# Gated attention: squares of the queries split from those of the keys, and one ScalarE operation per head over two PSUM banks

## The edit

Two pieces of ScalarE's work are altered. The projection signals a new semaphore, q_ready, after the last matmul of the tile's first bank (the queries); ScalarE squares the four query heads after that signal, and waits for proj_ready, the end of the tile's whole projection, only ahead of the two keys. And take, which had one operation per bank and head (256 elements in a partition, four in all), now has one per head over both banks (512 elements, two in all). Its semaphore rises once where it rose twice, and the waits on it are renumbered.

```diff
@@ project(h, i), TensorE
+                    if bank == 0:
+                        last.then_inc(s["q_ready"], 1)
                 last.then_inc(s["proj_ready"], 1)
@@ values(u, r), TensorE
-                    pe.wait_ge(s["cat_taken0"], 2 * u + 2)
+                    pe.wait_ge(s["cat_taken0"], u + 1)
                 else:
-                    pe.wait_ge(s["cat_taken1"], 2 * u)
+                    pe.wait_ge(s["cat_taken1"], u)
@@ squares(h, i), ScalarE
-                act.wait_ge(s["proj_ready"], n + 1)
+                act.wait_ge(s["q_ready"], n + 1)
...
                 for j in range(6):
                     bank = PROJ + 2 * (i % 2) + j // 4
+                    if j == 4:
+                        act.wait_ge(s["proj_ready"], n + 1)
                     last = nc.scalar.activation(square[:, i % 2, j, :], ps[:, bank, ...], ACT.Square,
                                                 scale=float(HD) ** -0.5, accum_out=sumsq[:, i % 2, j:j + 1])
@@ take(u, r), ScalarE
-                for j in range(2):
-                    act.wait_ge(s["pv_ready"], 4 * u + 2 * r + j + 1)
-                    dst = y16[:, r].rearrange("p h (q b s) -> p b q h s", q=4, b=2)[:, j]
-                    src = ps[:, cat_bank(u, r) + j, :].rearrange("p (q h s) -> p q h s", q=4, h=HPG)
-                    for h in range(HPG):
-                        kind, head = u // 2 % 2, HPG * (u // 4 * 2 + r) + h
-                        last = nc.scalar.activation(dst[:, :, h, :], src[:, :, h, :], ACT.Copy, scale=r_smooth[...])
-                    last.then_inc(s[f"cat_taken{r}"], 1)
+                act.wait_ge(s["pv_ready"], 4 * u + 2 * r + 2)
+                both = ps[:, cat_bank(u, r):cat_bank(u, r) + 2, :].rearrange("p b (q h s) -> p b q h s", q=4, h=HPG)
+                for h in range(HPG):
+                    kind, head = u // 2 % 2, HPG * (u // 4 * 2 + r) + h
+                    last = nc.scalar.activation(y16[:, r, h, :].rearrange("p (q b s) -> p b q s", q=4, b=2),
+                                                both[:, :, :, h, :], ACT.Copy, scale=r_smooth[...])
+                last.then_inc(s[f"cat_taken{r}"], 1)
@@ quantise(u, r), VectorE
-                dve.wait_ge(s[f"cat_taken{r}"], 2 * u + 2)
+                dve.wait_ge(s[f"cat_taken{r}"], u + 1)
```

More of the change, by code:

```diff
@@ L156, in gated_attention @@
                  "w_in", "wp_in", "wt_summed", "wt_centred", "wt_hi_done", "wt_lo_done", "wp_hi_done", "wp_lo_done",
-                 "proj_ready", "sq_done", "rstd_step", "rstd_ready", "normed", "v_copied", "tq_ready", "tk_ready",
+                 "q_ready", "proj_ready", "sq_done", "rstd_step", "rstd_ready", "normed", "v_copied", "tq_ready", "tk_ready",
                  "tq_copied", "tk_copied", "scores_ready", "max_done", "shifted", "exp_done", "total_done",
@@ L444, in take @@
                     act.wait_ge(s["catq_ready"], 2 * (u - 1) + r + 1)
-                for j in range(2):
-                    act.wait_ge(s["pv_ready"], 4 * u + 2 * r + j + 1)
-                    dst = y16[:, r].rearrange("p h (q b s) -> p b q h s", q=4, b=2)[:, j]
-                    src = ps[:, cat_bank(u, r) + j, :].rearrange("p (q h s) -> p q h s", q=4, h=HPG)
-                    for h in range(HPG):
-                        kind, head = u // 2 % 2, HPG * (u // 4 * 2 + r) + h
-                        last = nc.scalar.activation(dst[:, :, h, :], src[:, :, h, :], ACT.Copy, scale=r_smooth[:, kind, head:head + 1])
-                    last.then_inc(s[f"cat_taken{r}"], 1)
+                act.wait_ge(s["pv_ready"], 4 * u + 2 * r + 2)
+                both = ps[:, cat_bank(u, r):cat_bank(u, r) + 2, :].rearrange("p b (q h s) -> p b q h s", q=4, h=HPG)
+                for h in range(HPG):
+                    kind, head = u // 2 % 2, HPG * (u // 4 * 2 + r) + h
+                    last = nc.scalar.activation(y16[:, r, h, :].rearrange("p (q b s) -> p b q s", q=4, b=2), both[:, :, :, h, :],
+                                                ACT.Copy, scale=r_smooth[:, kind, head:head + 1])
+                last.then_inc(s[f"cat_taken{r}"], 1)
             def exponent(u, r):
```

## The computation

```python
def _L0_xattn_ref(hidden_states, cond, ...):
    ln_out = _ln(hidden_states, ln_w, ln_b)
    q = _fp8_linear_pertensor(ln_out, wq, wq_scale, q_in_scale).reshape(b, s, g, hpg, d)
    q = _ln(q, qln_w, qln_b)                      # a norm over each head's 128 numbers
    k = _fp8_linear_pertensor(ln_out, wk, ...);  k = _ln(k, kln_w, kln_b)
    v = _fp8_linear_pertensor(ln_out, wv, ...)
    core = _gqa(q, k, v).reshape(b, s, nh * d)    # scores, softmax, values
    qx = ...; kx, vx = jnp.split(einsum(cond, w_kv_x), 2); xout = _gqa(qx, kx, vx)
    cat = jnp.concatenate([core, xout], axis=-1)
    catq = _div_clamp_fp8(cat, proj_smooth)       # divide per column, clip, bf16, fp8
    return jnp.einsum('bsi,oi->bso', catq, wproj) * (proj_in_scale * proj_w_scale)
...
x = x + jnp.tanh(g_xattn[0]) * _L0_xattn_ref(...)
```

## The kernel as it stood

| what | value |
|---|---|
| median of 3 runs | 946.53 us (935.7 to 946.65) |
| span of the profiled execution | 928.5 us |
| TensorE busy | 826.8 us, 89% |
| VectorE busy | 701.3 us, 76% |
| ScalarE busy | 541.4 us, 58% |
| GpSimd busy | 334.9 us, 36% |
| first and last transpose of normalised tiles | 33.3 us, 400.8 us |
| granted TensorE clock in those slices | 8 or 9 tenths of full speed |

### Its profile

How to read it: one execution, slowest core, us unless ns; L and a number is a source line. 1 busy time by engine, 2 the same in 40 slices (tenths; PEclk the granted TensorE clock), 3 DMA queues, 4 the chain that set the end, 5 groups by cost and what they waited for, 6 DMA issues and landing times. The chain is left out here.

```text
span 928.5 us, 16800 instructions
## 1 busy us (share of the span) xinstructions
PE 826.8 (89%) x6132; PEld 666.2 (72%) x6132; DVE 701.3 (76%) x1061; ACT 541.4 (58%) x1580; POOL 334.9 (36%) x477
## 2 busy tenths in 40 slices
PE   1579989998999999978899999999899997999998
PEld 1467778778877887866687888887555554888886
DVE  7798999989998899788566555556788986566643
ACT  5767777777877787752453333333677774333432
POOL 1234444434443444342421222330376543032420
PEclk8789999999999999989899999999999997999999
DMA  4101010101010100005412333330200002111001
GB/s 162 46 2 68 2 69 2 70 1 70 1 69 1 69 2 24 1 1 178 139 62 82 102 112 119 119 82 10 69 2 1 2 2 68 35 35 62 5 1 46
DMA packets 13708, 46.31 MB, mean 50 GB/s; under 512 B 1952, under 2 KB 5376, under 8 KB 11328
## 3 DMA queue, kind: packets, MB, share of 16 engines
q1 hardware_dynamic: 13488, 45.27, 14.3%
q10 hardware_dynamic: 144, 0.03, 0.0%
HBM read 44.12 MB, written 1.18 MB: 49 GB/s over the span
## 5 line engine op out<-in xcount | busy, mean ns | idle before, releaser
L418 ACT ACTIVATE square<-ps 128x128 bf16<-128x128 f32 x384 | 100.3, 286 | 30.2 <-PE ps L242 30.1
L1357 POOL TENSOR_TENSOR moe_w_lo<-moe_w_all,moe_w_hi 128x384 fp32r<-128x384 f32 x48 | 56.2, 1204 | 122.1 <-ACT moe_w_hi L1467 122.1
L242 PE MATMUL ps<-wt_hi,xq 128*128 128x512 f32 (+1 forms) x256 | 88.0, 361 | 11.4 <-DVE wt_lo L650 10.7
L575 POOL TENSOR_TENSOR rstd<-rstd,half_neg 128x6 f32<-128x6 f32 x64 | 94.4, 1475 | 5.0
L580 POOL TENSOR_TENSOR probs<-probs,total 128x512 f32<-128x512 f32 x32 | 45.5, 1422 | 117.5 <-DVE total L696 117.5
L1976 ACT ACTIVATE ca_probs<-ps 128x512 f32<-128x512 f32 x128 | 69.5, 595 | 27.8 <-PE ps L1890 26.6
L1483 ACT CAST moe_in_hi<-moe_inner 128x512 fp32r<-128x512 f32 x48 | 29.8, 621 | 93.4 <-DVE moe_inner L1564 93.4
L418 ACT ACTIVATION_READ_ACCUMULATOR square<-ps 128x1 f32 x384 | 83.4, 218 | 0.0
L242 PE MATMUL ps<-wt_lo,xq 128*128 128x512 f32 (+1 forms) x256 | 83.2, 346 | 0.0
L668 DVE TENSOR_TENSOR qn<-ps,rstd 128x768 f32<-128x768 f32 x64 | 60.4, 952 | 28.5 <-POOL rstd L575 28.4
L1396 PE MATMUL ps<-moe_hT_hi,moe_w_hi 128*128 128x512 f32 x192 | 75.8, 395 | 5.0 <-POOL moe_w_lo L1357 4.4
(11 more groups left out here) (240 smaller groups left out, 2426.2 us busy)
## 6 DMA issues: line engine op xcount, KB each, us to landing
moe_w_all<-in_experts SPq DMA_DIRECT2D x8, 1152.0 KB, 7.4
w_in<-in_wt SPq DMA_DIRECT2D x8, 1024.0 KB, 5.7
moe_shares<-route_rows SPq DMA_DIRECT2D x14, 384.0 KB, 3.6
wp_in<-in_wp SPq DMA_DIRECT2D x8, 512.0 KB, 3.5
moe_shares<-route_rows SPq DMA_DIRECT2D x14, 256.0 KB, 4.0
ffn_codes<-in_codes SPq DMA_DIRECT2D x8, 384.0 KB, 3.2
ffn_w_scales<-in_code_scales SPq DMA_DIRECT2D x8, 384.0 KB, 3.7
moe_shares<-route_rows SPq DMA_DIRECT2D x14, 128.0 KB, 3.7
```

What stands on the lines that cost most here:

```text
L242: last = mm(ps[:, first + bank, col:col + width], left[:, c, tokens], w[:, c, wcol:wcol + width], start=(j == 0), stop=(j == len(steps) - 1))
L418: last = nc.scalar.activation(square[:, i % 2, j, :], ps[:, bank, (j % 4) * P:(j % 4) * P + P], ACT.Square, scale=float(HD) ** -0.5, accum ...
L575: nc.gpsimd.tensor_tensor(rstd[:, i % 2, :], rstd[:, i % 2, :], k.half_neg[:, 0:6], ALU.pow).then_inc(s["rstd_ready"], 1)
L1357: last = nc.gpsimd.tensor_tensor(w_lo[:, b, cols], w_all[:, b, cols], w_hi[:, b, cols].bitcast(F32), ALU.subtract)
```

## Timing with the edit

| | before | after |
|---|---|---|
| median | 946.58 us (932.92 to 946.85, 6 runs) | 911.81 us (909.87 to 912.29, 6 runs) |
| span of the profiled execution | 928.5 us | 910.2 us |
| last transpose of a normalised tile | 400.8 us | 383.3 us |

The account below looks back on a forecast made before the run. TensorE and VectorE, nearly full in the attention, were held up by one chain per tile: projection, squares, 1/std, normalise, transpose. Terms of 13, 2 and 1 us less 4 gave 12 us: 934 us, between 922 and 946 us.

Parts of the forecast that it names:

- The first tile: First tile of each attention unit: early squares save an estimated 0.8 us a unit over 16 units, 13 us.
- 1.1 us at best: Squares in a unit's beginning: at best they end 0.6 us after the projection instead of 1.7 us.
- this collision: GpSimd's 1/std falls on VectorE's rounding to fp8 and stretches it; 3% more time over 410 us would be 12 us.
- a lower granted clock: TensorE's granted clock sinks as its pauses vanish; alternative to the collision, 3% more time over 410 us would be 12 us.
- The later tiles and the take: Third and fourth tiles, behind the long output product: 2 us; shorter take, perhaps 0.3 us of 1.57 us, mostly off-path: 1 us.
- The ceiling: VectorE's 28.4 us of waiting for 1/std in the attention caps the gain; all 28 us would give 918 us.
- less 4 that VectorE's order gives back: Attention: 4 us taken off the 16 us because VectorE's fixed order returns some of the gain in later waits.

## Looking back

### Why the direction was right and the gain too small

**The main cause.** At the head of each unit TensorE stood still until VectorE had normalised the unit's first tile, and starting four of the six squares one PSUM bank earlier shortened that wait. The forecast named this wait and the chain that ends it: projection, squares on ScalarE, 1/std on GpSimd, normalise on VectorE, transpose. With the early squares and the old take the attention ended 16.2 us earlier, of the 17.5 us of the whole change; with the shorter take alone, 0.2 us earlier.

The 17.5 us can be added up on the 12 units 3 to 14 of 0 to 15, from the first projection of unit 3 to that of unit 15. The busy time of each engine in this stretch, first the kernel before, then the kernel after (PEclk is the granted clock as a share of 2.4 GHz):

```profile
core 0: us, PE busy (x) PEld busy (x) DVE busy (x) ACT busy (x) POOL busy (x), PEclk, DMA share, GB/s
96.71:379.46 282.75, 256.55 (x2450) 225.43 (x2449) 257.44 (x371) 216.07 (x873) 124.39 (x120) 0.98 0.09 31
97.12:362.37 265.25, 252.89 (x2450) 221.44 (x2448) 258.42 (x372) 208.38 (x826) 124.50 (x121) 1.00 0.09 33
```

TensorE's waits for the normalise in the same stretches, before and after (us in total, times, longest us):

```profile
PE ps L251 <- DVE qn L668: 21.4, 12, 2.2
PE ps L253 <- DVE qn L672: 9.0, 12, 1.5
```

TensorE's idle time fell by 13.8 us (26.2 to 12.4 us), 13.0 us of it ahead of the first tile (21.4 to 8.4 us; the other 0.6 us of the second line are the third tile's). Its busy time for as many matmuls fell by 3.7 us; that goes with the clock, see below.

**The first tile: forecast 13 us.** The forecast took 0.8 us a unit on 16 units; measured were 1.08 us a unit on these 12, 13.0 us. That both come to 13 is in part luck, because the way there was not as forecast. With the early squares on the first tile alone, and the shorter take, the 12 units took 14.8 us less. From the end of the first tile's projection to its first transpose, mean of these 12 units in the trace:

| step | before | after |
|---|---|---|
| squares end after the projection | 1.69 us | 0.75 us |
| ScalarE to GpSimd | 0.08 us | 0.08 us |
| the two GpSimd operations of 1/std | 2.59 us | 1.82 us |
| VectorE starts the normalise after them | 0.03 us | 0.67 us |
| normalise, and on to the transpose | 1.02 us | 1.01 us |
| projection to first transpose, in all | 5.41 us | 4.33 us |

The squares gave 0.94 us a unit, within what the forecast allowed (0.8 us expected, 1.1 us at best). The GpSimd step, which the forecast held constant, became 0.77 us shorter; this term was missing from the sum. Not all of it could be used: VectorE, which goes through its work in a fixed order, still had the rounding of another result in front of it and took back 0.64 us. In all 12 units of the kernel after it goes from that rounding into the normalise without a pause, and in nine of them 1/std had been ready 0.7 us or more before.

What the shorter GpSimd step was worth can be estimated from these traces, unit by unit. Had it kept the length it had in the same unit of the kernel before, 1/std would have come after VectorE's rounding in nine units (not quite the same nine), by 0.35 to 0.54 us, 4.0 us in all. By this estimate 4 us of the 13.0 us are GpSimd's and 9 us are the squares'; the squares' lead was 11.3 us (12 times 0.94), so VectorE's order took back some 2.3 us of it.

**Why GpSimd became faster.** Its work did not change; what VectorE does meanwhile did. The timeline of a unit's beginning in the kernel before:

```profile
263.55 0.28 ACT L418 ACTIVATE square<-ps 128x128 bf16<-128x128 f32 x1 [0.94 <-PE ps L242]
...
265.19 1.23 DVE L101 TENSOR_TENSOR catq<-scaled,power 128x1024 fp32r<-128x1024 bf16 x1
265.28 1.19 POOL L571 TENSOR_TENSOR rstd<-sumsq,eps 128x6 f32<-128x6 f32 x1 [2.06 <-ACT square L418]
...
266.55 1.32 POOL L575 TENSOR_TENSOR rstd<-rstd,half_neg 128x6 f32<-128x6 f32 x1
```

An addition over 6 columns takes 1.19 us here and ends at 266.47 us, 0.05 us after the last operation of VectorE's rounding (L101, two inputs in SBUF, 1.23 us). So it was in all ten cases of this trace in which the addition started during L101 with more than 0.2 us of it left: it ended 0.05 to 0.06 us after L101. The power that follows (L575) took 2.30 to 2.31 us in the six cases in which it started 0.1 us into L101, and 1.32 us at its shortest. In the kernel after, in the same place of a unit, the addition takes 0.23 us, because the squares end earlier and it runs ahead of L101 (it starts at 255.65 us, L101 at 256.60 us); the power then takes 1.77 us. No run took L101 away from GpSimd's pair, so the cause rests on these coincidences. The view of the tile rstd, all 64 tiles, in the kernel before:

```profile
L571 POOL TENSOR_TENSOR rstd<-sumsq,eps x64: 189/199/1193, 30.4 to 397.3; 128x6 f32<-128x6 f32 x64
L575 POOL TENSOR_TENSOR rstd<-rstd,half_neg x64: 1318/1321/2307, 30.9 to 397.6; 128x6 f32<-128x6 f32 x64
```

Both operations stretch by up to 1.0 us over their median. The Trainium skill, SBUF — State Buffer, section "SBUF: two separate sides", says that a VectorE operation with two SBUF inputs and a GpSimd operation that reads SBUF exclude each other for the whole operation, whichever starts first. This trace agrees where VectorE started first: the addition ended 0.05 us after L101. It does not agree where GpSimd started first: in the kernel after, nine operations L101 began while GpSimd's power was running and took 1.22 to 1.23 us, as they all did.

The forecast had named this collision as a danger that the change would bring. It was there before, and it moved: at the first tiles GpSimd's pair became shorter (2.59 to 1.82 us), at the second and third it became longer (1.59 to 2.02 us and 1.85 to 2.21 us). There it cost little, since VectorE came to the normalise 0.6 and 1.7 us (means) after 1/std was ready.

It also explains a part of what the cut of VectorE's rounding gave the kernel before, where two operations were shortened but not L101, and the attention ended 12.4 us earlier: GpSimd's pair took 2.15 us instead of 2.59 us at the first tiles, 5.3 us over the 12 units, and TensorE's idle time there fell by 5.2 us (21.4 to 16.2 us). Some 3 us more are the half-clock stretches, which were gone; the remaining 4 us were not traced. VectorE's work was on the path before the change too, in part by way of GpSimd.

**The clock went the other way.** The forecast named a lower granted clock as a danger once TensorE's pauses vanish. It rose. In the kernel before three stretches of 3.4 us at 1.2 GHz lie between 100 us and the end of the attention's transposes (at 199, 294 and 318 us), after the change none; its next one begins at 395.8 us, behind them. Their price can be read from two units of the kernel before with the same work, the ninth and the thirteenth:

```profile
core 0: us, PE busy (x) PEld busy (x) DVE busy (x) ACT busy (x) POOL busy (x), PEclk, DMA share, GB/s
215.47:238.13 22.66, 20.08 (x211) 18.19 (x209) 20.69 (x30) 17.94 (x73) 10.41 (x10) 1.00 0.19 71
309.69:333.36 23.67, 21.37 (x210) 19.56 (x209) 20.25 (x30) 17.64 (x73) 10.16 (x10) 0.93 0.18 68
```

The unit with one such stretch is 1.0 us longer, so the three cost some 3 us, and the change got them back; the 3.7 us by which TensorE's busy time fell are mostly these. TensorE's busy share between 100 and 380 us was 91% before and 95% after. What set off each stretch was not tried; the stretches were also gone in the kernel before with the cut rounding, at a busy share of 93%.

**The later tiles and the take: forecast 2 us and 1 us.** In units 3 to 14 the later tiles add 2.7 us to what the first tile and the take give (14.8 against 17.5 us). Alone with the take, with the first tile left as it was, they shortened these units by 4.4 us, some 2 us of it by two half-clock stretches less. On top of the early squares the shorter take is worth 1.3 us (17.5 less 16.2); alone it gave 0.2 us in an execution that had one half-clock stretch more, which is 1.2 us at the same clock.

**The ceiling.** The forecast set VectorE's 28.4 us of waiting for 1/std as the most that could be gained. 17.4 us of it went. In units 3 to 14 VectorE no longer waits ahead of the first tile's normalise at all (11.8 us before). The second of a group's two units with self-attention (units 5, 9 and 13) shows the limit: VectorE had no idle time ahead of a normalise there before (0.0 us), and such a unit, from its first projection to that of the next, went only from 22.8 to 22.7 us, while the others lost 1.4 to 2.4 us.

**The sum.** Forecast: 13 us for the first tile, 2 for the later ones, 1 for the take, less 4 that VectorE's order gives back: 12 us, 1.3%. Measured over the 12 units: 9 us from the squares of the first tile after what VectorE's order took back (estimate), 0.8 us in TensorE's other waits, 4 us from GpSimd's shorter step (estimate) and 3.7 us in TensorE's busy time, 17.5 us in all. So the terms that the forecast had come to some 10 us, near its 12; the gain was larger by the two that it put at nothing or on the side of the losses, GpSimd's step and the clock.

The forecast held within 2% to be likeliest (0.76) and gave faster by over 2% a chance of 0.2; measured is 2.4% faster. By that ratio its starting point of 946.5 us becomes 924 us, just inside the range of 922 to 946 us; the plain median of 911.8 us lies below it.

### What to carry to other kernels

Where the engine that is nearly full stands still once per unit, follow the chain that ends that wait and start its first link on the part of the data that is ready: here four of six squares, signalled one PSUM bank early, gave 13 us of TensorE's waiting back, together with the GpSimd step that became shorter behind them. Look at what runs beside each link as well: a link's duration can depend on which operation of another engine it meets, so moving it by 0.9 us shortened it by 0.8 us here. A shorter operation on an engine with slack is worth little: the take became 0.3 us shorter (1.57 to 1.26 us), twice a unit, and the unit 0.1 us. And where a run differs from its companion in half-clock stretches, take their price out before two gains are added or compared.

### What the runs showed of the hardware

- GpSimd's addition over 6 columns took 0.19 us at its shortest. Where it started during VectorE's rounding operation with two SBUF inputs (1.22 to 1.23 us), with more than 0.2 us of that left, it ended 0.05 to 0.06 us after that operation, and took up to 1.19 us in the kernel before. VectorE's operation kept its length in both kernels, also when a GpSimd operation was already running.
- A unit with a stretch of 3.4 us at 1.2 GHz was 1.0 us longer than its twin without one (23.67 and 22.66 us). The granted clock between 100 and 380 us rose from 0.98 to 1.00 as TensorE's pauses became shorter; what moved it was not tried.
